# Norm chain of the first group re-timed, last group run without a successor, its end by tile, input products on six banks

### What does this kernel compute?

```python
x = x + layernorm(attention(layernorm(x)))         # 8 heads, 2 latent KV heads, causal, wo
h = silu(n @ w1.T * w1_s) * (n @ w2.T * w2_s)      # n = layernorm(x), 128 -> 512
h = gelu(h @ h1.T * h1_s); h = gelu(h @ h2.T * h2_s)
x = x + layernorm(h @ w3.T * w3_s)                 # 512 -> 128
```

### What does the change do?

- `NEXT`: y is copied out at step 27 and projected at step 29; the first norm is scaled at 29 and the second at 32; `cut` stands at 33 and has bank `s_max[2]`; turning, copy and low part all stand at 36; y of group 1 is turned at 38.
- The third pair of input products (m = 2) goes to `psY` and `psO` instead of the first two ring banks. TensorE waits for the copies of y there, and for the second product of VectorE at m = 3.
- The last group no longer projects, normalises, turns or loads for a group that does not exist.
- The last output is added to x by VectorE in four tiles and stored as two DMAs of two tiles each, in place of one addition on GpSimd and one DMA; and `o_turn(GROUPS)` moves into the branches.

```diff
 
 
 NEXT = {name: STEP for STEP, names in {
-    27: ("y_turn",), 28: ("y_out", "project"), 29: ("attention_moments", "attention_rstd"),
-    30: ("attention_normalise", "add_attention"), 31: (), 32: ("x1_moments", "x1_rstd"),
-    33: (), 34: ("x1_normalise",), 35: ("n_turn", "n_out"), 36: ("n_low", "cut"), 37: ("y_turn_1", "y_out_1"),
+    27: ("y_turn", "y_out"), 29: ("project", "attention_moments", "attention_rstd", "attention_normalise"),
+    30: ("add_attention",), 32: ("x1_moments", "x1_rstd", "x1_normalise"), 33: ("cut",), 36: ("n_turn", "n_out", "n_low"), 38: ("y_turn_1", "y_out_1"),
 }.items() for name in names}
 
 
...
-                            dve.tensor_copy(F.cut_count[0:1, 0:1], s_max[0][0:1, 0:1]).then_inc(F.cut_known, 1)
+                            dve.tensor_copy(F.cut_count[0:1, 0:1], s_max[2][0:1, 0:1]).then_inc(F.cut_known, 1)
...
-                            pe.matmul(s_max[0][0:1, 0:1], F.cut[:, :], W["ones"][:, :], start=True, stop=True)\
+                            pe.matmul(s_max[2][0:1, 0:1], F.cut[:, :], W["ones"][:, :], start=True, stop=True)\
...
         y_banks = (psY, psO)
+        inputs = [ring[n % 4] for n in range(2 * MT)]
+        inputs[4:6] = y_banks
...
# SyncE
-                    sp.wait_ge(F.y_turned, KV * (j + 3))
-                    F.load_y(sp, j + 4, u)
...
+                    if j + 4 < GROUPS:
+                        sp.wait_ge(F.y_turned, KV * (j + 3))
+                        F.load_y(sp, j + 4, u)
...
-                sp.wait_ge(stored[0], 16 * (2 + GROUPS // 2))
+                for t in range(0, TPG, 2):
+                    sp.wait_ge(last_ready, t + 2)
+                    row = (GROUPS - 1) * GT + t * P
+                    sp.dma_start(out[row:row + 2 * P, :].rearrange("(t p) d -> p t d", p=P), on[:, t:t + 2, :])\
+                      .then_inc(last_stored, 16)
...
# GpSimd
                 F.rstd_of(pool, "o", GROUPS + 1)
-                add_ffn(GROUPS, GROUPS // 2, 0)
...
# ScalarE
-                        act.activation(sg[m % 2][:, :], ring[2 * m % 4][:, :], ACT.Silu, scale=W["s1"][:, m:m + 1])\
+                        act.activation(sg[m % 2][:, :], inputs[2 * m][:, :], ACT.Silu, scale=W["s1"][:, m:m + 1])\
...
-                            if layer == 2 and m == 2:
+                            if layer == 2 and m == 2 and j + 1 < GROUPS:
                                 F.n_out(act, j + 1, psN)
-                    F.y_out(act, j + 2, y_banks)
+                    if j + 2 < GROUPS:
+                        F.y_out(act, j + 2, y_banks)
...
# VectorE; the same condition stands before x1_moments, x1_normalise and n_low
-                    F.attention_moments(dve, j + 1, psX)
-                    F.attention_normalise(dve, j + 1, psX)
+                    if j + 1 < GROUPS:
+                        F.attention_moments(dve, j + 1, psX)
+                        F.attention_normalise(dve, j + 1, psX)
...
                 output_moments(GROUPS)
-                output_normalise(GROUPS)
+                F.normalise(dve, "o", GROUPS + 1, on, lambda t: psO[:, t * P:(t + 1) * P], on_ready)
+                dve.wait_ge(on_ready, GROUPS + 1)
+                for t in range(TPG):
+                    dve.tensor_tensor(on[:, t, :], on[:, t, :], W["x"][:, (GROUPS - 1) * TPG + t, :], ALU.add)\
+                       .then_inc(last_ready, 1)
...
# TensorE
                         for m in range(MT):
-                            if m >= 2:
-                                pe.wait_ge(prod_done, MT * j + m - 1)
+                            if m == 2:
+                                pe.wait_ge(yT_ready, KV * min(j + 2, GROUPS))
+                            if m == 3:
+                                pe.wait_ge(prod_done, MT * j + 2)
                             for n, w in enumerate(("w1", "w2")):
-                                product(ring[2 * m % 4 + n][:, :], w, 0, m, xh[:, :], xl[:, :], True, True)\
+                                product(inputs[2 * m + n][:, :], w, 0, m, xh[:, :], xl[:, :], True, True)\
                                     .then_inc(in_ready, 1)
-                        pe.wait_ge(nrm_ready, j + 1)
-                        F.project(pe, j + 1, psX)
+                        if j + 1 < GROUPS:
+                            pe.wait_ge(nrm_ready, j + 1)
+                            F.project(pe, j + 1, psX)
...
-                            if layer == 2:
+                            if layer == 2 and j + 1 < GROUPS:
                                 F.n_turn(pe, j + 1, psN)
...
-                        for c in range(KV):
-                            F.y_turn(pe, i + 1, u, c, y_banks[c])
-                        pe.wait_ge(xl_ready, 1 + j + 1)
+                        if j + 2 < GROUPS:
+                            for c in range(KV):
+                                F.y_turn(pe, i + 1, u, c, y_banks[c])
+                        if j + 1 < GROUPS:
+                            pe.wait_ge(xl_ready, 1 + j + 1)
...
                     groups(pe, body)
+                    o_turn(GROUPS)
...
                 with pe.Else():
                     feed_forward(True)
-                o_turn(GROUPS)
```

More of the change, by code:

```diff
@@ L1125, in finish @@
         o_ready, oT_ready, o_turned, on_ready = sem("o_ready"), sem("oT_ready"), sem("o_turned"), sem("on_ready")
-        res_ready = sem("res_ready")
+        res_ready, last_ready, last_stored = sem("res_ready"), sem("last_ready"), sem("last_stored")
         stored = [sem(f"stored{u}") for u in two]
@@ L1154, in body @@
                 def body(i, j, u):
-                    sp.wait_ge(F.y_turned, KV * (j + 3))
-                    F.load_y(sp, j + 4, u)
-                    sp.wait_ge(res_ready, 1 + j + 1)
-                    sp.dma_start(out[ds(j * GT, GT), :].rearrange("(t p) d -> p t d", p=P), res[1 - u][:, :, :])\
-                      .then_inc(stored[1 - u], 16)
-                groups(sp, body)
-                for u in two:
-                    sp.wait_ge(F.y_loaded[u], 16 * (2 + GROUPS // 2))
-                sp.wait_ge(stored[0], 16 * (2 + GROUPS // 2))
+                    if j + 4 < GROUPS:
+                        sp.wait_ge(F.y_turned, KV * (j + 3))
+                        F.load_y(sp, j + 4, u)
+                    if j + 1 < GROUPS:
+                        sp.wait_ge(res_ready, 1 + j + 1)
+                        sp.dma_start(out[ds(j * GT, GT), :].rearrange("(t p) d -> p t d", p=P), res[1 - u][:, :, :])\
+                          .then_inc(stored[1 - u], 16)
+                groups(sp, body)
+                for t in range(0, TPG, 2):
[3 more added lines that the diff above has]
+                      .then_inc(last_stored, 16)
+                sp.wait_ge(last_stored, 16 * TPG // 2)
+                sp.wait_ge(stored[0], 16 * (1 + GROUPS // 2))
                 sp.wait_ge(stored[1], 16 * (1 + GROUPS // 2))
@@ L1189, in body @@
                     low(j, 1)
-                    F.rstd_of(pool, "a", 1 + j + 1)
-                    F.add_attention(pool, j + 1)
+                    if j + 1 < GROUPS:
+                        F.rstd_of(pool, "a", 1 + j + 1)
+                    if j + 1 < GROUPS:
+                        F.add_attention(pool, j + 1)
                     F.rstd_of(pool, "o", j + 1)
-                    F.rstd_of(pool, "b", 1 + j + 1)
+                    if j + 1 < GROUPS:
+                        F.rstd_of(pool, "b", 1 + j + 1)
                     add_ffn(j, i, u)
@@ L1261, in body @@
                         dve.wait_ge(silu_done, MT * j + m + 1)
-                        dve.scalar_tensor_tensor(out=full[:, m, :], in0=ring[2 * m % 4 + 1][:, :],
+                        dve.scalar_tensor_tensor(out=full[:, m, :], in0=inputs[2 * m + 1][:, :],
                                                  scalar=W["s2"][:, m:m + 1], in1=sg[m % 2][:, :],
@@ L1272, in body @@
                     low(1, 2)
-                    F.x1_moments(dve, j + 1)
+                    if j + 1 < GROUPS:
+                        F.x1_moments(dve, j + 1)
                     low(1, 3)
                     output_normalise(j)
-                    F.x1_normalise(dve, j + 1)
+                    if j + 1 < GROUPS:
+                        F.x1_normalise(dve, j + 1)
                     low(2, 0)
@@ L1279, in body @@
                     low(2, 2)
-                    F.n_low(dve, j + 1, psN)
+                    if j + 1 < GROUPS:
+                        F.n_low(dve, j + 1, psN)
                     low(2, 3)
```

### What does the profiler show before the change?

The page is one execution under the profiler, slowest core; times in us unless marked ns, Lnnn a source line. Parts: engine busy times, 40 slices in busy tenths (PEclk is TensorE's granted clock), DMA queues, the critical chain, the costliest instruction groups (busy, mean ns, idle before and its releaser), DMA issues. The chain is left out here.

```text
span 894.8 us, 13881 instructions
## 1 busy us (share of the span) xinstructions
PE 838.1 (94%) x4510; PEld 604.6 (68%) x4510; DVE 649.5 (73%) x1752; ACT 555.8 (62%) x1010; POOL 661.2 (74%) x512
## 2 busy tenths in 40 slices
PE   5857999999999999999999999999978999999994
PEld 4434767667677676676766766767656777877773
DVE  7957677777777777777777777777764777777764
ACT  2531767666666665576666666666645777777783
POOL 3630999899898898998989989889962344444432
PEclk9975999999999999999999999999999999999997
DMA  5578230430403303223043041231001011100011
GB/s 148 177 220 256 100 89 1 106 69 21 92 30 75 90 17 90 48 59 90 1 106 78 13 103 30 65 90 48 1 0 48 24 36 36 36 13 34 26 36 49
DMA packets 25766, 59.23 MB, mean 66 GB/s; under 512 B 4704, under 2 KB 13920, under 8 KB 22368
## 3 DMA queue, kind: packets, MB, share of 16 engines
q1 hardware_dynamic: 25696, 58.35, 24.0%
HBM read 37.32 MB, written 14.20 MB: 58 GB/s over the span
## 5 line engine op out<-in xcount | busy, mean ns | idle before, releaser
L744 POOL TENSOR_TENSOR rest<-prob 128x896 f16<-128x896 f32 (+2 forms) x315 | 505.0, 1634 | 57.4 <-ACT prob L845 57.4
L845 ACT ACTIVATE prob<-s_t 128x512 f32<-128x512 f32 (+1 forms) x576 | 302.6, 573 | 175.6 <-PE s_t L1002 91.6
L892 DVE TENSOR_REDUCE mpart<-s_max 128x1 f32<-128x512 f32 x384 | 261.2, 690 | 105.0 <-PE s_max L988 101.5
L988 PE MATMUL s_max<-ks,qs 96*128 96x512 f32 (+3 forms) x640 | 281.6, 449 | 4.9 <-DVEq L880 4.7
L1043 PE MATMUL acc<-prob,vs 128*99 128x512 bf16 (+3 forms) x640 | 224.4, 356 | 3.5 <-ACT qs L829 1.8
L1045 PE MATMUL acc<-rest,vs 128*99 128x512 f16 (+3 forms) x640 | 214.2, 346 | 0.0
L1002 PE MATMUL s_t<-qs,ks 128*128 128x512 f32 (+3 forms) x640 | 200.8, 386 | 0.0
L888 DVE CUSTOM_DVE_ANT_0 s_max<-s_max,mask_q 128x128 f32<-128x128 f32 (+3 forms) x256 | 125.9, 497 | 33.2 <-PE s_max L988 32.0
L988 PEld LDWEIGHTS s_max<-ks,qs 96*128 96x128 f32 x640 | 124.5, 196 | 29.1 <-issue 4.9
L1002 PEld LDWEIGHTS s_t<-qs,ks 128*128 128x128 f32 x640 | 121.3, 195 | 9.9 <-ACT prob L845 0.4
L1043 PEld LDWEIGHTS acc<-prob,vs 128*99 128x99 bf16 x640 | 80.0, 125 | 44.4 <-issue 8.7
(11 more groups left out here) (136 smaller groups left out, 988.7 us busy)
## 6 DMA issues: line engine op xcount, KB each, us to landing
ks<-k_parts SPq DMA_DIRECT2D x48, 256.0 KB, 6.3
qs<-q_parts SPq DMA_DIRECT2D x46, 256.0 KB, 4.2
vs<-v_parts SPq DMA_DIRECT2D x16, 396.0 KB, 4.8
ql<-y_lat SPq DMA_DIRECT2D x12, 512.0 KB, 2.9
q_parts<-qh SPq DMA_DIRECT2D x16, 256.0 KB, 2.2
q_parts<-ql SPq DMA_DIRECT2D x2, 2048.0 KB, 15.2
ffn_w_raw<-in_ffn_w SPq DMA_DIRECT2D x8, 352.0 KB, 3.0
out<-f_res SPq DMA_DIRECT2D x8, 256.0 KB, 2.3
```

Source lines behind the costliest of these rows:

```text
L744: eng.tensor_tensor(rest[n][:, 0:width], prob[n][:, 0:width], prob[n][:, :].bitcast(BF16)[:, 1::2][:, 0:width], ALU.subtract).then_inc(don ...
L845: act.activation(prob[k % NP_BUF][:, at:at + width], s_t[n % ST_BANKS][:, 0:width], ACT.Exp, scale=ESCALE).then_inc(exp_done, 1)
L892: dve.reduce_max(found, scores, AX.X).then_inc(max_done, 1)
L988: pe.matmul(bank[:, 0:width], qs[e][0:SROWS, q:q + P], ks[e][0:SROWS, c * GT:c * GT + width], start=True, stop=True).then_inc(smax_ready, 1)
```

### How long did it take before?

| | before |
|---|---|
| median of 3 runs | 895.27 us (895.24 to 897.98) |
| profiled execution, its own time | 896.67 us |
| span of the profile | 894.8 us |
| TensorE busy (matmul) | 838.1 us, 94% |
| VectorE busy | 649.5 us, 73% |
| ScalarE busy | 555.8 us, 62% |
| GpSimd busy | 661.2 us, 74% |
| mean granted clock of TensorE | 0.971 |

### What was predicted before the run?

The prediction took the steady groups to be bound by TensorE and summed hand-over, steady groups, last group and end as 895.3 + 1.5 - 0.5 - 1.8 - 3.2 = 891.3 us, between 888.8 and 894.8 us.

### Did it help?

New time over old: 0.9961, so close to no change.

| | before | changed |
|---|---|---|
| median, 20 runs each | 896.0 us (894.25 to 898.11) | 892.55 us (890.28 to 896.82) |
| ratio, 95% interval | | 0.9961 (0.995 to 0.9971) |
| span of the profiled execution | 894.8 us | 889.1 us |
| its own time | 896.67 us | 891.19 us |

The change made the kernel 0.39% faster, 3.5 us; the interval says 2.6 to 4.5 us. The forecast was 4.0 us less. The two profiled executions lie 5.5 us apart, more than the medians: that of before ran 0.7 us over its median, that of the changed kernel 1.4 us under its own.

A forecast was written before the change was run, and what follows sets the result against it.

The forecast's parts named there:

- The end: Behind the join of TensorE's branches: moving the last turning saves 2.7 us, adding and storing by tiles about 0.5 us.
- The last group: Last of eight feed-forward groups: projection and turning go, but waits they hid stay; about 1.8 us saved.
- The hand-over: From attention to the first feed-forward group: the 4.00 us wait is moved, not removed, costing about 1.5 us net.
- The steady groups: Feed-forward groups: six banks remove the third input pair's wait, the fourth still waits; 0.5 us saved in all.

### Why was the prediction right, and which of its steps were off?

The main cause of the faster time is the turning of the last output, moved from behind the join of TensorE's two branches into each branch. With that line moved alone the kernel took 893.52 us where the one before took 896.23 us on the same chip, ratio 0.9966 (0.9954 to 0.9977): 2.7 us of the 3.5 us that the whole change gained (ratio 0.9961). In the profile before, TensorE started it 2.38 us behind ScalarE's copy, its only operand, and took 1.13 us; moved, 0.04 us and 0.67 us. The code behind the join starts late although nothing else is awaited, and TensorE's clock is at half by then. The Trainium skill, in "Runtime: NRT & Kernel Launch", "Instruction fetch mechanics", says that a taken branch to a target outside the loaded pages stalls until the page is fetched. The trace agrees: in the kernel before, the DMA records have a read of 16 KB on an instruction queue that starts at 882.65 us, between the last product and the turning at 885.14 us; with the turning in the branches no such read stands there, and one starts at 883.82 us, behind the turning. In both profiles with the turning behind the join there is such a read between the last product and the turning, in the six with the turning in the branches there is none. The records do not say which engine the read is for, so it is inferred and not shown that the 2.38 us are this fetch. It is shown that the place of the code makes them.

**The end: right.** The forecast gave 2.7 us to this move and 0.5 us to adding and storing by tiles. Moved alone, the stretch from the last part of w3 to the end fell from 13.48 to 10.66 us, 2.82 us; with the tiles it is 9.85 us, another 0.8 us against a forecast of 0.5 us. It goes with VectorE in place of GpSimd (four additions in 0.90 us against 0.19 and 1.27 us with a hand-over between the engines) and with a last store of 128 KB instead of 256 KB (1.9 us to landing in the median, 2.3 us before); the two were not tried apart.

**The last group: right mechanism, 0.3 to 0.5 us too much.** The forecast was 1.8 us from 3.3 us of work that goes, since projection and turning had covered waits. Done alone, the change shortened the group by 1.26 us and the kernel by 1.5 us (ratio 0.998, 0.9968 to 0.9991); in the changed kernel the group is 1.47 us shorter. The uncovered waits are there: 0.53 us for GpSimd's low part where the projection was, and 0.89 us for VectorE's last low part before w3, where TensorE did not wait while the turning of y stood in front. One term was too large: the wait before the turning of n was put at 0.5 us and was 0.14 us of idle time in the profile before.

**The hand-over: right mechanism and size, with the clock left out of the sum.** The forecast: the new steps move the wait instead of removing it and cost 1.5 us net, from a stall of 3 us before the product of step 32 and one of 5 us before the cut product (TensorE's count of the weights with a low part), where 4.00 us and smaller waits stood. The first stall was 3.09 us. The second was 2.91 us in the profile of the changed kernel, but not because VectorE was earlier. TensorE ran at half clock from 659.2 to 662.6 us, between the two waits, and so came late to the second. In another profile with the same steps (the one where GpSimd's addition was held back) TensorE had full clock there, and the two stalls were 3.09 and 4.55 us, near the forecast. The cut product started 18.56 to 18.58 us behind the turning of y either way, so that half clock cost nothing. The hand-over took 31.91 us against 30.54 us, 1.4 us more.

What the sum left out is the half clock behind the last of the long waits, which both tables have. TensorE worked in it for 3.4 to 4.7 us in four profiles with the old table, and for 3.0, 4.6 and 5.9 us in three with the new one, where the hand-over took 31.91, 32.83 and 33.31 us. The new table with the cut at step 28 had full clock from 666 us on, and its hand-over took 30.52 us. If half of each such time is taken off, an estimate, the old table comes to 28.7 to 28.9 us and the new one to 30.4 to 30.5 us: about 1.6 us from the order of steps, as forecast, and the rest of the spread from the clock. No run held the waits and changed the clock alone.

By medians the table cost more than the forecast. The changed kernel with the old table took 890.15 us (ratio 0.9932, 0.9913 to 0.9951, of six runs), 2.4 us under the changed kernel's median, and the intervals of the two ratios just overlap; the profiled hand-overs differ by 1.9 us in the mean. So the table costs about 2 us and is the part of the change that is better left out. With the cut at step 28 the kernel took 890.21 us (0.9914 to 0.9946), as little as with the old table.

**The steady groups: right mechanism, less than half the size.** The forecast was that six banks move the wait from the third to the fourth input pair and give 0 to 0.1 us a group, 0.5 us in all. The wait did move, and it shrank: in a middle group from 0.41 us before the third pair to 0.23 us before the fourth, and the middle groups took 24.83 us instead of 25.00 us. With four banks again the kernel took 894.32 us, 1.8 us over the changed kernel (ratio 0.9977 against 0.9961, with overlapping intervals). By the profiles the term is 1.2 us: 1.0 us over the first seven groups, of which the first (27.27 us in both kernels) gained nothing, and 0.2 us in the last, 23.05 us with the last group's change alone against 22.84 us in the changed kernel.

**The sum.** The terms as profiled, +1.4 - 1.0 - 1.5 - 3.6, make 4.7 us; the medians differ by 3.5 us (2.6 to 4.5). The profiled execution of before ran 0.7 us over its median and that of the changed kernel 1.4 us under its own. The changed kernel's profile has the shortest hand-over of the three with the new table (31.91, against 33.31 and 32.83 us) and no middle group in which VectorE's low part lost the start against GpSimd's addition. With six banks the two instructions start within 0.03 us of one another, and when GpSimd's is first, VectorE's takes 1.83 us instead of 0.69 us. In two other profiles with six banks two and three groups behind the first lost it, at 1.15 us each. Four profiles with four banks had no such loss behind the first group, as VectorE led by 0.09 us or more there, against 0.03 us or less with six. How often it happens was not counted over runs; holding the addition back removed it, but cost 0.28 us in every middle group and gave no gain (893.42 us). So the time came out near 4.0 us partly by luck. The gains of the six banks (0.5 us forecast, 1.2 us in the profiles) and of the end (3.2 us, 3.6 us) were put too low, that of the last group (1.8 us, 1.3 to 1.5 us) too high, the table cost about 2 us instead of 1.5 us, and the lost starts had no term; these errors cancel. That the lost starts and the clock make up the 1.2 us between profiles and medians is likely and not shown.

### What carries over to other kernels?

Look at the last instruction of an engine behind a branch or join: idle time put down to "issue" while its only operand is ready was here a price of the place in the program, and the cheapest thing to take away. When steps of a chain are moved among the steps of another engine's work, list for each blocking wait what stands behind it in program order. Of a low clock, ask what it delays: between two waits it only shortened the second, behind the last one it cost about half its length. And when a wait is shortened, check which pair of instructions on VectorE and GpSimd now starts together.

### What did the runs show of the hardware?

- An elementwise operation of VectorE with two operands in SBUF (0.69 us) and one of GpSimd (1.30 us) do not overlap: the one that starts 0.01 us later takes 1.83 us (VectorE) or 1.84 us (GpSimd), the length of both less a little. The Trainium skill, "SBUF — State Buffer", section "SBUF: two separate sides", calls the port pair that they share an exclusive lock for the whole instruction, and these rows agree. The start decides 1.15 us of a group, as TensorE waits for VectorE's part and not for GpSimd's.
- TensorE's turning of the last output, four transposes, took 1.13 us after 3.1 us of idleness at a granted clock of 0.5, and 0.67 us at full clock when it came 0.8 us behind other work.
- Executions of the same instructions had half clocks of different place and length in the hand-over. With the new table TensorE worked at half clock behind the cut product for 3.0, 4.6 and 5.9 us, and from that product to the first input product it took 13.35, 14.24 and 14.74 us. With the old table it was 3.4, 3.4, 4.4 and 4.7 us behind the wait of 4.0 us, and the hand-over took 30.54, 30.57, 31.12 and 31.08 us.
- TensorE at half clock between two waits for VectorE came 1.6 us later to the second, which then took 2.9 us instead of 4.5 us; the product behind it started at the same place, 18.56 and 18.58 us behind the turning of y.
